# A new order of all steps and a new table of zero products in a two-layer kernel

### What is the reference?

```python
x = x + attention(layernorm(x))                # A: state = state * decay + k v^T, out = q state
x = x + moe(layernorm(x))                      # B: top 2 of 8, silu(x W1) * (x W3) @ W2
x = x + ssm(layernorm(x))                      # C: conv, silu, h = dA * h + dBx, y = sum of h * C
x = x + moe_with_shared(layernorm(x))          # D: top 2 of 8, and two shared experts for all rows
```

### Which lines change?

Both strings are replaced. The steps, their number and their inner order within each chain stay the same; the sequence in which the chains are merged is another one. The table of zero products has 1,073 entries in place of 1,099 (those steps of its kinds that come behind a given step), and asks for 2,640 zero products in place of 2,806. Nothing else differs. The strings are cut here to their first and last lines.

```diff
 ORDER = (
-    "AAAAAAAAAAPAAAAWAAAAAAAWAAAAWAAokAksoWAosqkWAoskksqAoqwAskAwoWwAqqwAwsoqAsowqkkswAwoqsoqsowAsAAwAoqwwqossoAq"
-    "qAWwoAswwsowqwAqsqAWAwAAAPAWAWAAAAAAPAAAAPAAAAAkAAAoAsoqPksWkowqPsoAkwqsPoqAsPwAoPkqPAoAswsPokAkPCkPqswAwoqA"
...
-    "TMVSRGUSTEZeLTMMSLGREeeNeUVEKZSEULVEVSNLZeEuvlGNTRuEvNUZlKeGEVSnMnTZSuSNELaluZvUMvnVnlESSLFGaFJGIFGOINJOGEGJ"
-    "GQIFJZIFOGFOGQJFQOIGOFGIJOGFFQQIFOGJOGFIOIGIFQOOFOIJGIJFJOFIGIQJOIQIQOJQJQJQQJQJQGQQ"
+    "AAAAAAAAAAAAAWAAAAAAAAAWAAAWAWAoWososqAsoAsqoAAwWqAswqAoqwAwsokAqwwAsoqswAowAAkqksokwwskoqsAoqowAksqskAwoPqA"
+    "WqwoAAskwsoqqwsqAWwwAAAWAwAPAWAAAAAAAAAAAPAPAAAAAoAsAoCqPPswokkqsoqWPAsoqPAwAwAksoAPqosksoPPPwqAwAwAsoqqwAwA"
...
+    "CSRCTeGUeMMeTELEEULNMEKEEVULRVVVZENZEvLvVuNTuUlNMEneEanvZuLlvVZNSElZTGJuMUlLanFnFNJESJFOQISFGJOeOGIIKRQJFQQO"
+    "JSQFOFGZFJISOGJeGISFOQIGJFOFOFGIJQGQOIGJFOFOSSOGFJOGGQIIIJQQGJQQJFGQJQGIGIIQIGGIGOOQ"
 )
 
 WARM = (
-    "caaamdacaacagaaaaaccaacaaabafnccfaaaaabbceabaaacaaacaadaaaaaaaebkaajaaaaaeaaaaaaaaaaaaaaaaaecbaacaaabaabaaac"
-    "acaaaaaaabaaaaaaaaaaababaacaaaaaaaaaaaaaaaaaaaaabaaaaacaaaaaaaaaaaaaaaaaaaaaaaaaaaaaeaaaaaaaaaaaaaaaaaaaaaaa"
...
+    "hasacahaabaabiacabaaaeajeabaaaabaanaacaaaeaeaaacadaaaafafcaaaaaacfaaaaaaaaaaaabaaaaabdalaacaaaaaaaaaaaaaaaaa"
+    "aacaaaaaaaaaaaaaaaaaaaaaaaaaaaaaaaaaaaaaaaaaaaaaaaaacabacaaaabaaaaaaaaaaabaaaaaaaaaaaaaaaaaababaabcaaaaaaaaa"
...
 )
```

More of the change, by code:

```diff
@@ L74 @@
 ORDER = (
-    "AAAAAAAAAAPAAAAWAAAAAAAWAAAAWAAokAksoWAosqkWAoskksqAoqwAskAwoWwAqqwAwsoqAsowqkkswAwoqsoqsowAsAAwAoqwwqossoAq"
-    "qAWwoAswwsowqwAqsqAWAwAAAPAWAWAAAAAAPAAAAPAAAAAkAAAoAsoqPksWkowqPsoAkwqsPoqAsPwAoPkqPAoAswsPokAkPCkPqswAwoqA"
-    "wAqwossCoCAqsowqqwossqAqowAPwwsoqwAAossqAwPwAqWWPPwAwPAAAAAAPPAAAXAAAAXAXAAAPWAXAAWAkoossoAqAAqPKAwoksPoKseq"
-    "AXXXwkAqXwkXokXAAseoAswPosPqkoPsAwPwqwoqARPksqPAowqswoPwAsPqRoqwRAswToqAskUoMsqTLKqwMUVRALsUUTwVMNAPRoXwqUsq"
-    "UwTLAALZMKeVwRUVwLAPUNAVSTLVUUVMTLAKAeUUAAZPKNRCMULUVPAPNZTeLAPUZAARVMAAeAPRLAVUUAKAPALAAAPVVXUNLAAoZAUXKXUT"
@@ L120 @@
-    "GQIFJZIFOGFOGQJFQOIGOFGIJOGFFQQIFOGJOGFIOIGIFQOOFOIJGIJFJOFIGIQJOIQIQOJQJQJQQJQJQGQQ"
+    "AAAAAAAAAAAAAWAAAAAAAAAWAAAWAWAoWososqAsoAsqoAAwWqAswqAoqwAwsokAqwwAsoqswAowAAkqksokwwskoqsAoqowAksqskAwoPqA"
+    "WqwoAAskwsoqqwsqAWwwAAAWAwAPAWAAAAAAAAAAAPAPAAAAAoAsAoCqPPswokkqsoqWPAsoqPAwAwAksoAPqosksoPPPwqAwAwAsoqqwAwA"
+    "osCsoqsowwqqoPwkssoAqwsokAwCAPPAqksowqkwAAwsqqPWPAwAAwAAAAAPAPWAXPAAAAAXAAAPXAWAAAAAoAXPosAkWsowKkqsXPReAPqX"
+    "ookwAswqqkRoAAPsXKokksAoqsowAPwAsqRokqwPwAwXPksqoPXPsqwXwPqAMowseAowLqsToRAUUqsTMMqoLwLAsVsoTRqUqwUKXwNVMUAP"
@@ new lines @@
+    "LwsUqTZLKVewURUANKAAVwALMUUTLKAAUMUPVATeAZPUVNLVUCRAPNAPVZULAARTLAeMUPSZXPAVVAPAVALUAKRAAPKUANUALAVAAeosLXeU"
+    "PMTVUZqoALsLVoKMNRUPksALUqZXTPUAkwoVSSwXqSTAkKUsPXoUMXAVqsosSXwkXeUAqwoAVVLPoUksqRTqLkPsXAwoUwPXLKsPZUoqAVoN"
+    "RAewKAMwsLowNVUqPwAkskPwUTqLsAosZSqqUwPeoVRwMsqqALUoNKsTMVPZAPqweLoXwLASsASqPUAUwwNRTAUAVLZAwKVPUPRAPMeAUVNS"
+    "ALPKUZPLPSGGUeUSTNPKRVPMVPAZAPSUPLRePPePANPUATLePUAZVAVAAPNAMLPAZVUPLAUAAUAAMATNAVZTLUULVMoUVVLosRKGsANGAUok"
+    "qUGTAwKqUsoMqLkZLGskqRewAMVVNosToLkVUZAUsLUARUSwoVqoVAqTsqKXkGGVUMwKAULUXeoTSswsCwkLNkkARwMUXoXeqAVLUwCCRACK"
@@ new lines @@
+    "CosUXCwqCAoXCCqKssLCXSCVZACCUwosCCoCqCAXsLUSXeXCXCKqCZLoNRXMCCTRCCCwACCbACsVqXoLqVwsAAwwSeqUNwqbdbwZdCwcxUwS"
+    "ANeXAdcXVhxUAAAAAAhXAAPLTPKAMbpXKAAUcxSAVXLAbAAAApAPUhAxAAeZNXdSpdRoSGeUcdhZPcxsydNLVAbRyRMeZKoAhsVdbpcobTMy"
+    "xUqLkSqcseKRpcNTkAUPboeUVPkSsRLLPhPPZAUyVoKpTxSSyRUhUVxwVPqNMTPchpPVoAbZLUMwPPPLKUUbxNsUbpRATVywTLhxZNdMqsLd"
+    "RVUydSekKUAwZoLUAehcLkVUUeoLcwSpqNKqTkVbUUsqVGRsoKxTMkMLyGVsVGkqMoULZqsoAxwNpSsAhULyUwcAocwLeVUKRAbVwoUdRZpS"
+    "qyeUcdLAqwsThKVKZwNopMUwGRLAULZssVqNxdMbodyqAUThURTewdNULMqKxoycUwVsqUbVZTswwSVeUNwASAeLUpVqAhwcxLyLVZUSAApP"
@@ new lines @@
+    "AMNyAAAPAhZPUGRLVyRULeGTAUPPMUKTSALPPKpLSMVxAGhAVTpPUUyMPNCPCBLPPCZAVPCUeULVCARPULKCPPNCUUVVATCCCCCZPAeCCUAA"
+    "CPLCMCSXCCCXAPXCXCCKACVPCALCCACPRMACKoTVsoCRCANZosACeUCACVqNUVUUkXXXxqAwoXsLkUNPbLqxXPLsehZdbdKPLoXeSUbPPxVA"
+    "ToZcNXXZdAusbVwhudTlUvplXAMSMpRUedvRqNcScyknxUbchUKLZcbAsoxTSVqXnXykLpPXXkVhpaybULohpdeXVAxUscxwdNywKKoyMqRU"
+    "XLwhkAwUNTbkVpeUZGqdsbkoAhLVLdSyRxxMwcsPeVTqUpZwLUsoUAULRMPNVScLsqxVKbwTKSUhohZUPNbVyMdcZAGppdRydSPLLwRsKxTU"
+    "oPVhqccyGebMSPsUUVLpqLdRVSKAPUNxZULqMLewcwoPqeVhbVURApTwoUKexyUbAsUZTVoNyMhuLcSGlblVKNhuvpZGsvxRwddSZRNUSBbT"
@@ new lines @@
+    "sUqwGceyqLcnpqhdULVwAKpMcSnaRyUyULxZVGhTepUNLwKVyxTMUVheLUSNUMRpRGVLAZKyATCUeCACwACACLAVAUCLUNKMUUVCSVCePARZ"
+    "LTACNVZUPMCTSUeCCLNGULKCUKCLPMRSLGPULUVVTVZUCUMCCMTKLVVRCCAPUVCSCPPUTCePVMPUKPACPPPCPLUKCPCGLUNCeCCPCAPCPCNC"
+    "RZLAUVTZNPXMVAGcebXAXUALUVAACLdcbAVxdKZAUANhAxAUXdPTMSZhpbAedLRLxAcpPVoLUUeXVdAbUXUTbPNhRopLsXVRKXyAxyMcUhyp"
+    "AVoxXscZPULNsXuVXXdbcSXXZleLxoNUbhXXydXuKvkZVSbdhAxNqqlsPvqoedZlpPAbuhnPolnxvuhSkRypwvTPXcbSPwykkcUKxpMhLcSb"
+    "swxeAPabUPVTPUpsPhncSxyKddKpMaUnRePdLVcoLpqPbRURqVAeyZUNwMTwsKRUTAXSMecoqhpxoSykKVGLLbTchksdeMURVKNcwbUkqTxd"
@@ new lines @@
+    "NpKBeSZLLAysySNAVoVRKxkNTwqURMysZZhASwhoqZpydUGSdMLRbTpxGMoycVeTUhwTLceSMNAZVewGxGpMqNhpLRKsUyoKwTsyCVsGGAKC"
+    "qNqZMwRoVCZLqLwCseRGUZCNVTMKCULTZewoAGUKSCMRGCqCNAwswqCCVoUSCsCLqMwVKCLTNCCCGeTwGZRPCDMCCeKKCUPPCeGCPRSCPVGK"
+    "CCUCLPGeSPCeCLKBCPePCVNVeRPNPCSPPZPKCTPGTPSCMNPNZcZRdUxPNMZcVGbdRLSPhKbLGSGbMeUSTxGMXRbUdTUVhXeRdxKLZLXXXNcT"
+    "cVRpZdMVLKpbhePpMUZTyUTxNhMyXVPZpNXUbSNyxNyLcSdLPZScVxPPSyhbeNXpbcVhpPXcZyXxhuybSbddpPxPybcxxecbbPhclPpKuXdP"
+    "vXyXXXXdXRunxudXhpyhXclpvvhnxZypnSRbclxTblRdaUdScddUhbyUMnLvKpdhxxpTVcMyLhLcUUTULNpaMZVyGhRSRxTepyhpVCGLyMCV"
@@ new lines @@
+    "RKLZCCUCeLCGVGNUKUTUCUVNMTeUeCCCCCKVCLUCVCLRSZUCCReNCUGZCUMCCLSCLKTCCVGVCCeMNZGGCGRCVCUCRGCUPUUCKLbGCTVMPNLb"
+    "LUPLCcPVVUTZeKSbxRcLUMbdKxUTeGVPKNhUUUbyMRdLcVZLSUGxphNTbeUNdZUyxVdPcMLLUdUVKphUVbPyZPxdVpxhcRLPePSRTLhbVNUB"
+    "dTVSGpMPcLUpxUeKhcShZdpbPcLRyMxKNVZhbyVdxSpUUpTcVPVGUMGdyLNUThbRVULcULexVbyySuLZpuhScePddMRNlGPZKTxypPbvxNcK"
+    "byhlpUnhZMLbPxdpvcheVUURPyUKcdUxyxpnTUbLLdGPVaUycMVNPhTpySdSUeVhpKSLUcLLVeRxVuhyZulSvKNUMpyCCCRTZvNlMeCnUCUC"
+    "LKVZVCnCTaLMCUPNeCCUSCUCVPCCXUZLXPCXCXLCCCVCCCXKCNCeCCVCCLSXCCPCCCUUxXbXNZycVhdLdyxpddPPbXXXbccexhbbPhdpSxpx"
@@ new lines @@
+    "PchbKpShbxhdpPcdcdduXXXbZupPcyeXPxXycKhXSPXKlPcpbPyKbxlXhpbcvvPxyhbRecxvRuyRpyhbpuxylRddTdxdcRMMblnLTUeehMTh"
+    "vdLcpGKUnyaMUTLpdnVVMxaGcTnyNhKpbeUdxhPKcZyRKLxybZRSVZGpSZRNVPGPUNyNMLGhpGTGVcMeGUxyTUeRSSKeNhLLVZTNpMUyCCTC"
+    "RVeRCSBUSLZKSMNNZTRKUVTLCCVRZMLCCRNMUVNZTCCGKPeCMPTCUeSPCKMCUTPCSRLZCMVLNPVCUPPZMTKCCPPCGCNPPCZLVCPPPKCCULGN"
+    "CKLGRPeCeSeGCCPZTUSCMGRVKeCNRZTMGCVCPbPZPGcLNeuXldRVudCcbxNlvXhMXULTpbeSvLZUKxRcdbbKSebnXxXVShKceTdupdnlhupN"
+    "XKXKySTVcxyUvalXMdXXXMbXdeyNvbhxhycXdZSeSSXUbxcXhXpLpNZxeVcyLxdnpyhKxbXphcpVnbXhZycyNySKpadcbSdybTxxchXTRpGh"
```

22 lines of the change are left out of this document (13 added, 9 removed).

### What does the profiler show before the change?

How to read it: one execution, slowest core, us unless ns; L and a number is a source line. 1 busy time by engine, 2 the same in 40 slices (tenths; PEclk the granted TensorE clock), 3 DMA queues, 4 the chain that set the end, 5 groups by cost and what they waited for, 6 DMA issues and landing times.

```text
span 1662.4 us, 34293 instructions
## 1 busy us (share of the span) xinstructions
PE 1471.3 (89%) x11998; PEld 1057.1 (64%) x11998; DVE 1354.6 (81%) x2194; ACT 944.3 (57%) x1667; POOL 911.3 (55%) x545
## 2 busy tenths in 40 slices
...
GB/s 278 261 17 104 130 174 176 217 168 284 273 239 148 263 193 283 247 204 278 233 234 174 232 267 225 298 313 289 174 261 243 166 223 278 222 221 239 286 126 70
DMA packets 293924, 361.92 MB, mean 218 GB/s; under 512 B 33752, under 2 KB 234360, under 8 KB 293496
## 3 DMA queue, kind: packets, MB, share of 16 engines
...
HBM read 306.09 MB, written 55.50 MB: 218 GB/s over the span
## 4 chain that ended last, share of the span: by engine, by line
PE 50%; DVE 17%; issue 11%; ACT 9%; POOL 6%; DMA 5%; SPq 1%; DVEq 0%; POOLq 0%; ACTq 0%
PE bank L1024 7%; PE bank L1102 6%; PE bank L982 4%; PE bank L934 4%; PE bank L972 4%; POOL rows L891 4%; DVE arena_c L1565 3%; PE bank L937 3%; PE bank L939 3%; PE bank L938 3%; DMA arena_c<-bc_rows 2%; DVE arena_a L1492 2%; DVE arena_c L1551 2%; PE bank L965 2%; PE bank L1161 2%
## 5 line engine op out<-in xcount | busy, mean ns | idle before, releaser
L910 POOL DMA_INDIRECT x<-outs,slot_idx x240 | 470.6, 1961 | 181.9 <-issue 98.1
L891 POOL DMA_INDIRECT rows<-xrow,slot_idx x240 | 354.4, 1477 | 233.1 <-ACT xrow L1270 85.6
L1024 PE MATMUL bank<-arena_c,ident 128*128 128x512 f32 x512 | 263.9, 642 | 49.7 <-DVE arena_c L1551 49.6
L1565 DVE TENSOR_TENSOR_SCAN arena_c<-arena_c 128x1024 f32<-128x1024 f32 x128 | 294.8, 2304 | 1.1 <-ACT arena_c L1323 0.2
L937 PE MATMUL bank<-xT_ring,mix 128*128 128x128 f16 (+1 forms) x1296 | 236.7, 222 | 16.1 <-ACT xT_ring L1347 9.3
L934 PEld LDWEIGHTS bank<-identh,zeroh 128*128 128x128 f16 x2806 | 183.9, 101 | 84.6 <-issue 55.0
L939 PE MATMUL bank<-xT_ring,mix 128*128 128x128 f16 (+1 forms) x1296 | 236.1, 221 | 0.0
L938 PE MATMUL bank<-xT_ring,mix 128*128 128x128 f16 (+1 forms) x1296 | 236.1, 221 | 0.0
L934 PE MATMUL bank<-identh,zeroh 128*128 128x128 f16 x2806 | 215.5, 224 | 14.0 <-DVE arena_a L1503 5.5
L1102 PE MATMUL bank<-mix 128*128 128x128 f32 (+1 forms) x1296 | 182.6, 285 | 20.0 <-ACT yrow L1368 15.9
L1102 PEld LDWEIGHTS bank<-mix 128*128 128x128 f32 (+1 forms) x1296 | 163.9, 196 | 41.8 <-ACT yrow L1368 19.6
...
## 6 DMA issues: line engine op xcount, KB each, us to landing
...
```

What stands on the lines that cost most here:

```text
L891: pool.indirect_dma_start(out=xs_d[q % ROW_SETS], out_offset=bass.IndirectOffsetOnAxis(ap=slot_idx[:, q % RJ, c, j:j + 1], axis=0), in_=xr ...
L910: pool.indirect_dma_start(out=x[:, b, j, :], out_offset=None, in_=y_d[q], in_offset=bass.IndirectOffsetOnAxis(ap=slot_idx[:, q % RJ, c, i ...
L1024: last = pe.matmul(bank[C_BANKS[h]][:], ident[:], half(hb[:, n % RR, :], h), start=(n == 0), stop=(n == NS - 1))
L1565: dve.tensor_tensor_scan(hb[:, n % RR, :], dA[:, n % RDA, :], hb[:, n % RR, :], 0.0, ALU.mult, ALU.add).then_inc(c_scan.sem, 1)
```

### How fast was the old version?

| what | value |
|---|---|
| time, median of 3 | 1666.24 us (1666.15 to 1677.74) |
| the profiled execution's own time | 1664.56 us |
| its span | 1662.4 us |
| mean granted TensorE clock | 0.957 of full speed |
| TensorE matmul busy | 1471.3 us (89%) |
| VectorE busy | 1354.6 us (81%) |
| ScalarE busy | 944.3 us (57%) |
| GpSimd busy | 911.3 us (55%) |
| moved by DMA | 361.92 MB, 218 GB/s |

### Did it help?

Run time stayed within half a per cent, up by 0.46%.

The change made the kernel a little slower: 1680.74 us against 1672.1 us, medians of 20 executions each, ratio 1.0046 with a 95% interval of 1.0027 to 1.0064, or 8 us (4.5 to 10.7). The profiled executions lie further apart, 1662.4 us and 1678.4 us of span, because that of the kernel before was one of its quicker ones.

What follows compares the result with a forecast made beforehand. No single engine was taken to set the end, with TensorE closest to a bound. The sum was 1666 - 4 - 10 = 1652 us, 8 times in 10 between 1628 and 1673 us.

Steps and rivals of the forecast that it cites:

- the first 950 us stay unchanged: Up to 950 us, with TensorE busy for 865.52 us, the forecast took the time as unchanged, as it did the tail.
- the start of the sum: Whole kernel before the change: 1666 us, from which the expected savings were subtracted.
- the term of 10 us: From 950 to 1600 us: up products using four banks run ahead, recovering a tenth of TensorE's 100 idle us, 10 us.
- the term of 4 us: TensorE's zero products: 166 fewer hold 13 us less, of which about three tenths count on the chain, 4 us.
- The prediction's way to the slower side: Weight loads collide with DMA row broadcasts and gathers, clock falls 0.02 over 650 us: 1684 us; over 1% slower, chance 0.13.

### Why was the prediction wrong?

The prediction was 1652 us, from 1628 to 1673 us, with 0.43 on a gain of over 1% and 0.44 on a change within 1%. The kernel took 1680.74 us and was 8 us slower than before (4.5 to 10.7), and the step that failed was one short sentence: that the first 950 us stay unchanged. The part up to the attention's end, which is nearly that stretch, became about 22 us longer. Another 6 us of the miss are in the start of the sum: 1666 us is the median of three executions, and that of twenty is 1672.1 us.

**The main cause: the new sequence of the steps up to the end of the attention costs more than the new sequence behind it gains.** With the new order up to the attention's end and the old order behind it, the kernel took 1693.59 us, ratio 1.0133, 22 us more than before (16 to 28). With the old order there and the new one behind, it took 1654.08 us, ratio 0.9896, 17 us less (11 to 24). The change has both, and 22 - 17 = 5 us is about what it measured. In the traces the attention's last scan starts at 886.6 us before and at 914.9 us after, with scans of the same 680 ns. TensorE was idle for 13 us more up to there and busy for 15 us more; up to 12 us of the latter are the lower level of its clock, at which it ran for 27 us of this stretch before and for 51 us after (37 to 51 us in the five traces with the new order and counts there, 27 and 34 us in the two with the old). How much of the lower clock follows from the waits is open, beyond one place where it fell right behind one (797.5 to 804.1 us idle, half the clock from 801.3 to 808.1 us).

**The gain behind the attention was real, but it came another way.** The sum took 10 us of TensorE's idle time between 950 and 1600 us as recovered by up products in four banks, and 4 us for fewer zero products. That part gained 17 us, so the size was about right. In the traces, though, no idle time was recovered: behind the attention's end TensorE is idle for 120.6 us before and for 123.1 us after (121 to 130 us in the five other traces with the new order and counts there). It is busy for 14.5 us less (651.8 and 637.3 us), and 13 us of that are zero products (126.0 and 113.1 us, 1664 and 1488 of them). So the term of 10 us isn't borne out, the term of 4 us was too small, and that their sum came near was luck. Nor do fewer zero products give the gain by themselves: the old order with the new, smaller counts took 1691.13 us, with 19 us more idle time behind the attention's end. The new order with the old counts took 1693.99 us. It is the new order that does without those 176 products; number and place of the products were only changed together, so what each is worth isn't shown. That the four banks are the reason was not tested, since the old order has the same four banks.

**Why the first part stayed out of the sum.** I took the change for one of the stretch that has four banks. But it replaced the whole sequence, and the first part has the same two banks as before, with TensorE at 91%: it had little to gain there and much to lose; that is my reading of the two shares, not a measurement. The loss is mainly the order's: with its own and with the old counts of zero products the new order is equally late near the attention's end, 29.4 and 30.1 us behind the quickest kernel (the one with the old order up to there). The old order is 1.6 us behind it with its own counts and 12.3 us with the new ones. The loss also has no single place. With the old order kept up to 600 us and the new one from there, the kernel took 1672.69 us (ratio 1.0003), which puts 18 us (give or take 8) between 600 us and the attention's end and 7 us (give or take 5) before 600 us.

**One place was taken apart.** Near 780 us GpSimd writes rows to the slots of their experts, in scatters, and among them does a power step for a layer norm. In the new order it reaches that step after 6 scatters in place of 8, stands 4.97 us there until VectorE delivers, and has 10 scatters waiting behind it. ScalarE's copy of 0.21 us that needs them waits 9.64 us, and TensorE then waits 6.58 us for a bank that ScalarE empties. With two scatters moved ahead of the power step and the copy ten places later, together with the eight scatters that follow it, that wait was gone and the kernel took 1672.08 us, ratio 1.001 (0.9989 to 1.0031), 6 us less than the change (give or take 5). So this place alone is worth about 6 of the net 8 us, though only a part of the first part's 22. The other places, mainly between 390 and 560 us (10 us in the traces) and around 820 us, are not explained step by step: moving a rank product earlier there, for which VectorE waited 6.1 us, took 1.8 us off the wait and nothing that shows off the time (1684.66 us).

**The prediction's way to the slower side.** It gave 1684 us, close to the 1680.74 us measured, but by another mechanism: weight loads colliding with row broadcasts, and a lower granted clock over the second stretch. VectorE's waits for the broadcast rows did grow, from 8.7 us to 27.6 us (lines 1560 and 1551 before, 1559 and 1550 after), but 19.7 us of the 27.6 lie behind the attention's end, in the part that became shorter; up to it they grew from 0.5 to 7.9 us, a minor share of the 28 us that the traces differ by there. The granted clock from 950 to 1600 us is 0.93 in both traces; a lower clock shows in the stretch ahead, up to the attention's end (0.98 before, 0.97 after).
